# A third attention layer moved to the form that loads values, streams probabilities and scales rows on VectorE

**Profiler page.** One profiled execution on the slowest core, in us unless ns is written; L12 is line 12 of the kernel. 1 busy time (PEld: TensorE's weight loads), 2 busy tenths in 40 slices (PEclk: granted clock), 3 DMA queues, 4 the chain that ended last, 5 costly groups with the idle time before them and its releaser, 6 DMA issues. The chain is left out here.

```text
span 4102.3 us, 67430 instructions
## 1 busy us (share of the span) xinstructions
PE 3765.3 (92%) x22072; PEld 2983.9 (73%) x22072; DVE 1830.3 (45%) x5531; ACT 1711.9 (42%) x4345; POOL 380.5 (9%) x473
## 2 busy tenths in 40 slices
PE   6999999999879999999969999999999996888888
PEld 5878877787668888888747776777777775666666
DVE  3645464546335555555423233332332334455544
ACT  3544454445333333433324444444444442333333
POOL 1101110111011101111000000000000001111110
PEclk9999999999979999999979999999999998899989
DMA  5000000000030000000020000000000000000000
GB/s 172 4 11 13 14 4 11 14 14 3 18 104 8 4 12 12 12 12 10 3 77 7 9 7 11 7 7 13 7 7 13 7 1 23 15 12 12 19 14 5
DMA packets 69119, 74.83 MB, mean 18 GB/s; under 512 B 17536, under 2 KB 66560, under 8 KB 67840
## 3 DMA queue, kind: packets, MB, share of 16 engines
q1 hardware_dynamic: 68864, 71.42, 5.8%
HBM read 64.01 MB, written 7.40 MB: 17 GB/s over the span
## 5 line engine op out<-in xcount | busy, mean ns | idle before, releaser
L161 PE MATMUL l_bank<-l_xT,weights_of_layers_and 128*128 128x224 f32 x2816 | 625.3, 377 | 37.9 <-DMA weights_of_layers_and<-in_L_xattn_w_fused 12.8
L161 PEld LDWEIGHTS l_bank<-l_xT,weights_of_layers_and 128*128 128x128 f32 x2816 | 557.1, 203 | 69.8 <-DMA weights_of_layers_and<-in_L_xattn_w_fused 13.1
L313 PEld LDWEIGHTS l_bank<-identity,l_p 112*125 112x125 f32 (+1 forms) x2432 | 370.0, 181 | 194.5 <-issue 28.2
L335 PE MATMUL l_bank<-l_cv,l_pT 125*112 125x17 f32 (+2 forms) x3840 | 454.0, 251 | 55.0 <-ACT l_pT L377 53.3
L335 PEld LDWEIGHTS l_bank<-l_cv,l_pT 125*112 125x112 f32 x3840 | 429.9, 178 | 66.0 <-ACT l_pT L377 35.5
L370 ACT ACTIVATE l_p<-l_p,l_nm 112x375 f32<-112x375 f32 x384 | 233.1, 607 | 495.7 <-DVE l_nm L398 494.7
L303 PE MATMUL l_bank<-l_ckT,l_qz 128*112 128x375 f32 x1024 | 424.3, 498 | 4.5 <-DVE l_qz L1808 3.9
L313 PE MATMUL l_bank<-identity,l_p 112*125 112x112 f32 (+1 forms) x2432 | 389.4, 272 | 23.5 <-ACT l_p L366 15.0
L161 PE MATMUL l_bank<-l_cT,weights_of_layers_and 128*128 128x375 f32 x832 | 327.4, 525 | 22.2 <-ACT l_cT L2335 17.4
L161 PE MATMUL l_bank<-weights_of_layers_and,l_cT 128*125 128x256 f32 (+2 forms) x960 | 294.8, 446 | 0.1
L726 POOL TENSOR_TENSOR l_ve<-l_mv,eps 112x2 f32<-112x2 f32 (+1 forms) x89 | 17.5, 196 | 2692.9 <-DVE l_mv L720 2692.9
(11 more groups left out here) (253 smaller groups left out, 5815.8 us busy)
## 6 DMA issues: line engine op xcount, KB each, us to landing
l_cx<-in_ctx SPq DMA_DIRECT2D x32, 375.0 KB
l_cT<-in_ctx_turned SPq DMA_DIRECT2D x32, 375.0 KB, 3.5
x_after_layer<-l_z SPq DMA_DIRECT2D x24, 224.0 KB, 2.4
l_x<-x_after_layer SPq DMA_DIRECT2D x24, 224.0 KB, 2.7
weights_of_layers_and<-in_L_xattn_w_fused SPq DMA_DIRECT2D x1, 2048.0 KB, 9.8
weights_of_layers_and<-in_L_xattn_w_ff SPq DMA_DIRECT2D x1, 2048.0 KB, 12.2
weights_of_layers_and<-in_L_xattn_lin_W SPq DMA_DIRECT2D x2, 1024.0 KB, 10.1
weights_of_layers_and<-in_L_xattn_sa_wkv SPq DMA_DIRECT2D x1, 2048.0 KB, 15.5
```

What stands on the lines that cost most here:

```text
L161: last = pe.matmul(out, left, right, start=(k == 0), stop=(k == len(pairs) - 1))
L313: last = pe.transpose(bank[:ph.keys, g * T:(g + 1) * T], p[:, m % PD, g * ph.keys:(g + 1) * ph.keys], ident[:T, :T])
L335: last = pe.matmul(bank[:T, g * w:(g + 1) * w], pT[:ph.keys, m % PD, t * T:(t + 1) * T], ph.val(j, r, t), start=(t == 0), stop=(t == ph.ti ...
```

**Starting point.**

| what | value |
|---|---|
| time, median of 3 runs | 4100.5 us (4096.11 to 4104.27) |
| profiled execution | 4104.04 us, its span 4102.3 us, mean granted TensorE clock 0.95 |
| TensorE / VectorE / ScalarE / GpSimd busy in the span | 3765.3 / 1830.3 / 1711.9 / 380.5 us |
| 2130 to 3400 us, nearly all of the third layer | TensorE 1222.77, VectorE 395.16, ScalarE 598.47, GpSimd 48.26 us of 1270 |
| one turn, 2789.9 to 2948.6 us | TensorE 152.11, VectorE 48.92, ScalarE 75.06 us of 158.7 |
| first product with the context of that turn and of the next | starts at 2795.54 and 2956.36 us, 160.8 us apart |
| bias and maximum of one cross head, VectorE (L398) | 543 ns, and 83 ns for its accumulator |
| exponential of one cross head, ScalarE (L370) | 607 ns |
| copy of one context key tile, ScalarE (L2313, 128x375) | 479 ns |

**Computes.**

```python
NUM_HEADS, HEAD_DIM, SCALE = 16, 64, 64 ** -0.5
def attention(x, ctx, ng, nbv, ncg, ncb, wq, wkv, wo, bo, rel_emb):
    xn, cn = layer_norm(x, ng, nbv), layer_norm(ctx, ncg, ncb)
    q = xn @ wq                                  # 256 -> 16 x 64
    k, v = jnp.split(cn @ wkv, 2, axis=-1)
    q, k, v = heads(q), heads(k), heads(v)
    sim = (jnp.einsum('bhnd,bhmd->bhnm', q, k) + rel_pos_bias(rel_emb, n, m)) * SCALE
    out = jnp.einsum('bhnm,bhmd->bhnd', jax.nn.softmax(sim, axis=-1), v)
    return merged(out) @ wo + bo
y = x + attention(x, x, ...)                     # own attention: 112 keys
z = y + attention(y, context, ...)               # cross attention: 375 keys
```

**Patch.**

`Columns` and `Part`, which the first layer uses already, replace `Attention` and `Phase` in the third. The values are now the loaded operand (64 columns for a head) and the transposed probabilities stream past (112 columns); two heads write to the two halves of the rows of one bank. The output comes out turned, so `output_turned` goes. ScalarE's exponential sums its rows, VectorE inverts the sums and multiplies the probabilities by them ahead of their transposes; the columns of ones go. Transposes come three steps after the scores, values four. The first batch's context keys are copied by VectorE instead of ScalarE, and VectorE copies the outputs. The first context of the next turn is turned in cross steps 24 and 25, the second in the stretch between the phases, and the next turn's queries come in cross steps 31 to 34 instead of the ending.

```diff
-        v, cv = sb("v", T, PAIR, H, DH + 1), sb("cv", CP, CT, H, DH + 1)
+        v, cv = sb("v", T, PAIR, H, DH), sb("cv", CP, CT, H, DH)
-        OT = sb("OT", 128, HT, T)
+        OT = sb("OT", 128, PAIR, HT, T)
...
-            return [P.got(f"cv{j}{CT - 1}{h // 8}")] if h % 8 == 0 else []
+            return [P.got(f"cv{j}{CT - 1}{h // 8}")] if h % 8 == 1 else []
...
-        own = Phase("s", True, H, DH, q, lambda j, h: kT[:, h // 2, j * T:(j + 1) * T], lambda j, h, t: v[:, j, h, :], own_ready,
-                    bias=lambda r: biasS[:, r * G:(r + 1) * G, :], val_ready=own_values_ready)
-        cross = Phase("c", False, H, DH, q, lambda j, h: ckT[:, h // 2, :], lambda j, h, t: cv[:, t, h, :], cross_ready,
-                      bias=lambda h: biasC[:, h, :], val_ready=cross_values_ready)
+        own = Part("s", PAIR * H // G, DH, T, lambda k, g: q(own_at(k)[0], own_at(k)[1] * G + g), ...
+                   lambda k, g, t: v[:, own_at(k)[0], own_at(k)[1] * G + g, :], own_ready, own_values_ready,
+                   lambda k: (f"sO{own_at(k)[0]}{own_at(k)[1]}", 0), ..., grouped=True)
+        cross = Part("c", PAIR * H, DH, T, lambda k, g: q(*cross_at(k)), lambda k, g: ckT[:, cross_at(k)[1] // 2, :], ...
+                     lambda k: (f"cO{cross_at(k)[0]}{cross_at(k)[1] // 8}", cross_at(k)[1] % 8 // 2 * T), cross_out, bias=lambda k: biasC[:, cross_at(k)[1], :])
-        beside_own = {0: [("cT00", "act")], 1: [("cT01", "act")], 2: [("ck00", "act")], ...
-                      6: [("ck04", "act")], 7: [("ck05", "act")], 8: [("sOT00", "act"), ("sOT01", "act")], 9: [("ck06", "act"), ("y0", "dve")],
-                      10: [("ck07", "act"), ("cv000", "act")]}
+        beside_own = {8: [("y0", "dve"), ("ck06", "dve")], 9: [("ck07", "dve")], 10: [("cv000", "act")]}
+        for t in range(6):
+            beside_own[2 + t] = [(f"ck0{t}", "dve")]
+        chain = [("cv010", "act"), ("y1", "dve"), ("cv020", "act"), ("cv001", "act"), ("yT", "act"), ("cv011", "act"), ("cv021", "act"), ("cT10", "act"), ("cT11", "act")] \
+            + [(f"cq{t}", "act") for t in range(4)]
-        beside_cross = {0: [("cT10", "act")], 1: [("cT11", "act")], 11: [("cv100", "dve")], ...
-                        15: [("cOT00", "act")], 19: [("cv101", "dve")], 20: [("cOT01", "act"), ("cv111", "dve")], ...
-                        22: [("z0", "dve")], 30: [("xT", "act")]}
+        beside_cross = {11: [("cv100", "dve")], 12: [("cv110", "dve")], 13: [("cv120", "dve")],
+                        19: [("cv101", "dve")], 20: [("cv111", "dve")], 21: [("cv121", "dve")], 22: [("z0", "dve")], 24: [("cT00", "act")], 25: [("cT01", "act")], 30: [("xT", "act")],
+                        31: [("q0", "act")], 32: [("q1", "act")], 33: [("q2", "act")], 34: [("q3", "act")]}
-        ending = [("q0", "act"), ("q1", "act"), ("cOT10", "act"), ("cOT11", "act"), ("q2", "act"), ("q3", "act"), ("k0", "act"), ("z1", "dve")] ...
+        ending = [("k0", "act"), ("z1", "dve")] + ...
-        O = Ring(ctx, nc, "l2_output", banks[4:5], cross.output_jobs())
-        A = Attention(ctx, nc, "l2", [own, cross], banks[0:2], banks[2:4], P)
+        O = Ring(ctx, nc, "l2_output", banks[4:5], own.output_jobs() + cross.output_jobs())
+        A = Columns(ctx, nc, "l2", [own, cross], banks[0:2], banks[2:4], O, 3, LAG_VALUES, 4, 4)
...
@@ tensor
-            def output_turned(i, name, j, half, outputs):
...
-                product(pe, P.bank(name)[:T, 0:D], [(OT[:, t, :], wt[:, t, :]) for t in range(HT)]).then_inc(P.full.sem, 1)
+                product(pe, P.bank(name)[:T, 0:D], [(OT[:, j, t, :], wt[:, t, :]) for t in range(HT)]).then_inc(P.full.sem, 1)
...
@@ vector
+            def context_keys(i, t):
+                name = f"ck0{t}"
+                dve.wait_ge(P.full.sem, P.count_full(i, name))
+                dve.tensor_copy(ckT[:, t, :], P.bank(name)[:, 0:S2]).then_inc(P.emptier(name).sem, 1)
...
-                    elif s == 24:
+                    elif s == 14:
                         measure_x(i)
-                    elif s == 26:
+                    elif s == 16:
                         center(i, "x", batches(x), batches(xhat))
```

More of the change, by code:

```diff
@@ L593, in scale, with gpsimd @@
             eng.tensor_tensor(own, own, wide(self.rs[:r, c:c + ph.n], 2, ph.keys * ph.tiles), ALU.mult).then_inc(self.scaled[ph.scaled_by].sem, 1)
-    def gpsimd(self, pool, i, parts):
+    def gpsimd(self, pool, i, parts, between=None):
         for ph in parts:
@@ L599, in gpsimd @@
                 self.scale(pool, i, ph, k)
+                if between:
+                    between(k)
     def output(self, eng, i, ph, k, copy):
@@ L2029, in q, with own_at, cross_at @@
             return qz[:, h // 2, h % 2, j * T:(j + 1) * T]
+        OT_of = OT[:, :, :, :].rearrange("p j n t -> p j (n t)")
+        LAG_VALUES = 4
+        def own_at(k):
+            return k // (H // G), k % (H // G)
+        def cross_at(k):
+            return k // H, k % H
         def own_ready(k):
@@ L2034, in own_values_ready @@
         def own_values_ready(k):
-            j, r = own.at(k)
+            j, r = own_at(k)
             return [P.got_before(f"v{j}{r // 2}")] if r % 2 == 0 else []
         def cross_ready(k):
-            j, h = cross.at(k)
+            j, h = cross_at(k)
             return ([P.got(f"cq{h // 4}")] if j == 0 and h % 4 == 0 else []) + ([P.got(f"ck{j}{h // 2}")] if h % 2 == 0 else [])
         def cross_values_ready(k):
-            j, h = cross.at(k)
-            return [P.got(f"cv{j}{CT - 1}{h // 8}")] if h % 8 == 0 else []
@@ new lines, in cross_values_ready, with cross_out @@
+            return [P.got(f"cv{j}{CT - 1}{h // 8}")] if h % 8 == 1 else []
+        def cross_out(k):
+            j, h = cross_at(k)
+            return OT_of[:, j, h // 8 * 4 * T:(h // 8 + 1) * 4 * T]
+        own = Part("s", PAIR * H // G, DH, T, lambda k, g: q(own_at(k)[0], own_at(k)[1] * G + g),
+                   lambda k, g: kT[:, own_at(k)[1] * 2 + g // 2, own_at(k)[0] * T:(own_at(k)[0] + 1) * T],
+                   lambda k, g, t: v[:, own_at(k)[0], own_at(k)[1] * G + g, :], own_ready, own_values_ready,
+                   lambda k: (f"sO{own_at(k)[0]}{own_at(k)[1]}", 0), lambda k: OT_of[:, own_at(k)[0], own_at(k)[1] * 2 * T:(own_at(k)[1] + 1) * 2 * T],
+                   bias=lambda k: biasS[:, own_at(k)[1] * G:(own_at(k)[1] + 1) * G, :], grouped=True)
@@ L2059, in layer2 @@
         for t in range(HT):
             beside_cross[2 * t + 2] = [(f"ck1{t}", "act")] + beside_cross.get(2 * t + 2, [])
-        ending = [("q0", "act"), ("q1", "act"), ("cOT10", "act"), ("cOT11", "act"), ("q2", "act"), ("q3", "act"), ("k0", "act"), ("z1", "dve")] \
-            + [(f"k{t}", "act") for t in (1, 2, 3)] + [(f"v{j}{half}", "act") for j in range(PAIR) for half in range(2)]
+        ending = [("k0", "act"), ("z1", "dve")] + [(f"k{t}", "act") for t in (1, 2, 3)] + [(f"v{j}{half}", "act") for j in range(PAIR) for half in range(2)]
@@ L2064, in names @@
         def names(jobs):
             return [job for job, _ in jobs]
[L2067 to L2072, removed]
+        jobs = [job for s in range(own.items + LAG_VALUES) for job in beside_own.get(s, [])] + chain \
+            + [job for s in range(cross.items + LAG_VALUES) for job in beside_cross.get(s, [])] + ending
@@ L2073, in layer2 @@
+        before_c, before_x = (names(jobs)[:names(jobs).index(n)] for n in ("cT00", "xT"))
         P = Ring(ctx, nc, "l2_product", banks[5:8], jobs)
-        O = Ring(ctx, nc, "l2_output", banks[4:5], cross.output_jobs())
-        cross.ring = O
-        A = Attention(ctx, nc, "l2", [own, cross], banks[0:2], banks[2:4], P)
+        O = Ring(ctx, nc, "l2_output", banks[4:5], own.output_jobs() + cross.output_jobs())
+        A = Columns(ctx, nc, "l2", [own, cross], banks[0:2], banks[2:4], O, 3, LAG_VALUES, 4, 4)
@@ L2175, in context_keys @@
                 name = f"ck{j}{t}"
-                for sem, count in P.free(i, name, P.got(f"cT{j}{KT - 1}")):
+                for sem, count in P.free(i, name, P.got("cT11") if j else P.got_before("cT01")):
                     pe.wait_ge(sem, count)
@@ L2185, in context_values, with attend @@
                 product(pe, P.bank(name)[:CP, 0:512], [(cT[:, kt, n * CP:(n + 1) * CP], V["ckv"][:, kt, a:a + 512]) for kt in range(KT)]).then_inc(P.full.sem, 1)
-            def output_turned(i, name, j, half, outputs):
[L2188 to L2195, removed]
+            def attend(i, name, j, wt, *more):
                 for sem, count in P.free(i, name, *more):
                     pe.wait_ge(sem, count)
-                product(pe, P.bank(name)[:T, 0:D], [(OT[:, t, :], wt[:, t, :]) for t in range(HT)]).then_inc(P.full.sem, 1)
+                product(pe, P.bank(name)[:T, 0:D], [(OT[:, j, t, :], wt[:, t, :]) for t in range(HT)]).then_inc(P.full.sem, 1)
             def queries(i, t):
@@ L2214, in own_side @@
             def own_side(i, s):
-                if s in (0, 1):
```

(101 more changed lines are left out.)

37 lines of the change are left out of this document (16 added, 21 removed).

**After the run.** The kernel now needs 2.4% less time.

| what | before | after |
|---|---|---|
| time, median | 4100.27 us (4096.11 to 4104.27, 4 runs) | 4002.34 us (4000.44 to 4004.28, 4 runs) |
| ratio | | 0.9761, 95% interval 0.9744 to 0.9778 |
| span of the profiled execution | 4102.3 us | 3998.7 us |
| third layer, from its first load of x to its last store | 1310.9 us | 1212.6 us |
| one turn of it (the one shown), from own scores to own scores | 160.8 us | 150.1 us |

The third layer gives 98.3 us. It starts 5.2 us earlier in this profile although nothing ahead of it changed (over the eight profiles of this case it starts between 2093.7 and 2101.0 us), so the two spans are 103.6 us apart while the medians are 97.9 us apart. Of the 98.3 us, 3.3 us lie ahead of the first turn, 13.3 us in the last turn and 81.7 us in the seven turns ahead of that, 11.7 us each.

What follows compares the result with a forecast made beforehand. TensorE was taken to bound the third layer. Per turn, 3.2 (transposes) + 4 (values) + 6.5 (idle) + 1.5 (clock) - 3 (given back) = 12.2 us, 98 us in eight turns, giving 4003 us, range 3975 to 4045 us.

Steps and rivals of the forecast that it cites:

- Transposes of the outputs: Third layer, TensorE: the 32 output transposes a turn are removed, 3.2 us a turn less.
- The values: Third layer's value matmuls, two heads side by side: 0.2 us a pair, 3 us in 16 pairs, 1 us in own steps.
- Idle time and clock: TensorE's waits and slow matmuls each turn: 6.5 us idle and 1.5 us of clock fall away, about 3 us idle returns.
- the 3 us that were to stay: Own steps and turn's start: the chain through scaling and the single output bank leave about 3 us idle a turn.
- the smaller waits: TensorE's waits at the end of the cross steps: filled by the queries, counted within the 6.5 us of idle removed.
- The context's wait of 1.56 us: Turn's start: TensorE's wait for the turned context falls away with the context turned a turn ahead, within the 6.5 us idle.
- VectorE's scaling: Cross steps: scaling costs VectorE 0.42 us a head, about 1.25 us with its other work, under TensorE's 1.4.
- the way to a slower kernel that the prediction named: VectorE waits in order for each exponential: cross steps take 1.86 instead of 1.43 us, 138 us, kernel 4140 us; slower chance 0.05.

**Why the prediction came out right, and which of its steps did not.**

The prediction was 4003 us and the time 4002.3 us. The mechanism was right, work taken from the engine that bounds the layer, but that the total was hit is luck in part. The prediction summed one turn, 12.2 us, and took it eight times. The turn shown became 10.8 us shorter: the work taken from TensorE was worth more than forecast (8.0 to 8.6 us instead of 7.2), the idle time and the slow matmuls much less (1.6 to 1.8 us instead of 5), and the rest, some 0.4 to 1.2 us, is in none of the terms below. The other 12 of the 98.3 us came from places that the sum did not treat apart: 3.3 us ahead of the first turn, 2.5 us more in the last turn than in the one shown, and 6 us in the other six turns together, three of which were longer before (161.5 to 162.3 us from load to load) than the one that was read (160.8).

**The main cause.** TensorE bounds the third layer (154.3 of 160.8 us busy in the turn shown before), and the new form of the attention takes work from it: the values are loaded and the probabilities stream past, two heads at a time, and the outputs need no transposes. 145.0 us are left, 9.2 us less (what the low clock adds is counted in both), of the 10.8 us that this turn became shorter. But the whole gain is had only with the moves: the contexts turned ahead, the queries in the last cross steps, the first context keys copied by VectorE. With the new form alone the kernel took 4061.9 us, with the moves alone 4076.3 us, with both 4002.3 us: 37 and 22 us faster apart, 98 us together. With the new form alone TensorE waited 5.7 us at the start of a turn for ScalarE's copies of the context, where it had waited 3.9 us before the change (2.32 us for the first probabilities, 1.56 us for the context), and then ran at a mean granted clock of 0.56 for 6.7 us: ScalarE's item of four exponentials takes 1.5 us instead of 1.1, and the first transposes, which had filled part of that stretch, come a step later. The moves take the wait for the context away and leave one of 2.97 us for the first probabilities.

**Transposes of the outputs, forecast as 3.2 us a turn less.** Right: the 32 are gone from the trace, and in the turn shown before they took 3.3 us, about 0.1 us each.

**The values, forecast as 3 us less in 16 cross pairs and 1 us less in the own steps.** Mis-sized. Two cross heads take 2.82 us after and 3.08 before; with a key product beside them 4.08 instead of 4.38. That is 0.26 to 0.30 us a pair where 0.2 was forecast, 4.2 to 4.8 us in 16 pairs instead of 3. The own items gained almost nothing, 0.06 us each (3.17 instead of 3.23 us a step), 0.5 us instead of 1. With the two heads of a pair one after the other, instead of alternating, the kernel took 4036.4 us, 34 more: the alternation, not the smaller weight, makes the cross pair cheap (60 ns a matmul against 81). By the Trainium skill, TensorEngine Tiling (Array Packing), Key Properties, different tiles can execute weight loads and matmuls in parallel. The cross pairs agree with that, 60 ns against 81; the own items do not show it, 66 ns a matmul in both orders. The same place says that a change of the tiling mode drains TensorE; the trace agrees with 0.10 us more on the group ahead of each pair's values and 0.10 us more on the group behind it.

**Idle time and clock, forecast as 8 us away (6.5 us of waits and 1.5 us of slow matmuls) and 3 us back, so 5 us a turn.** This step failed, and the mis-sized term is the 3 us that were to stay. At the start of the turn shown, the loss (waits and low clock, against the same work as it runs later) was 6.0 us before and 5.2 us after (5.4 us at the start of the turn ahead of it); the smaller waits were 2.7 us and are 1.7 us. So 8.7 us stood there before and 6.9 us or a little more are left, at most 1.8 us less and not 5. The context's wait of 1.56 us fell away as forecast, but the chain of the first item took its place: maximum, exponentials, inverse and scaling, 2.97 us of waiting where the kernel before had 2.32, then a key product of 2.71 us at the low clock where 1.44 is its time at the upper level. What the prediction did not know of is a pause of ScalarE in that chain, 1.49 us long, behind its first exponential of the turn. It is in the same turn of the trace before too (1.22 us). With two of the next turn's four value products placed in that gap the kernel took 0.9684 of the time before, 32 us less than the change as made, and both the wait and the low clock were gone: that is what the start of the turns had still cost. And the queries in the last cross steps, which the prediction had filling the smaller waits, bring a new one of 1.03 us for ScalarE's copy of the tokens; they still pay, since with the queries alone put back at the end the kernel took 0.9823 of the time before instead of 0.9761. Of the smaller waits only 1.7 us had stood at the end of the cross steps and behind it (1.03, 0.24 and 0.41 us); the other 1.0 us (0.31 and 0.67) stood elsewhere.

**VectorE's scaling, forecast to lie under TensorE's step.** Right in the cross steps. Scaling takes 416 ns and the inverse 158, a cross step about 1.2 us with the bias and maximum (544 and 83 ns), where TensorE needs 1.41 us at the least. With one more scaling of the same size for each cross head, 107 us of work, the kernel took 17 us more. So the way to a slower kernel that the prediction named, each step held by VectorE's wait for the exponential, did not come: VectorE waits for it 11.0 us in all in 256 items, because it takes the next item's maximum while ScalarE works.

**What to carry to other kernels.**

Where one engine bounds a stretch and its work is cut, look at once at what its neighbours must now deliver at the points where the pipeline starts anew: two parts of a change that are worth 37 and 22 us alone were worth 98 us together, because one lengthened the waits that the other took away. Between 2250 and 3200 us TensorE waited 13.0 us for turned contexts in the kernel before, 42.7 us with the new form alone, and not at all with the moves. Price an idle gap on TensorE with the slow matmuls behind it; filling a gap of 3.0 us a turn with two value products that stood at the end of the turn shortened the turn by 5.0 us, from 149.9 to 144.8. A forecast that hits the total should still be checked term by term and turn by turn: here an overrated idle term was made up for by an underrated work term and by 12 us from outside the turn that was read.

**What the runs showed of the hardware that was not expected.**

**ScalarE pauses at the start of each turn that a loop's jump back enters.** The first seven turns are the body of a loop; the last stands behind it. In a turn entered by the jump, ScalarE's timeline after the change is

```profile
2884.24 0.39 ACT L627 ACTIVATE l_p<-l_p,l_nm 112x112 f32<-112x112 f32 x1 [2.11 <-DVE l_nm L661]
2884.54 0.19 ACT L627 ACTIVATION_READ_ACCUMULATOR l_p<-l_p,l_nm 112x1 f32 x1
2886.21 0.39 ACT L627 ACTIVATE l_p<-l_p,l_nm 112x112 f32<-112x112 f32 x1 [1.49 <-issue]
```

and in the last turn, which stands behind the loop and is entered without a jump,

```profile
3183.37 0.39 ACT L627 ACTIVATE l_p<-l_p,l_nm 112x112 f32<-112x112 f32 x1 [1.50 <-DVE l_nm L661]
3183.66 0.19 ACT L627 ACTIVATION_READ_ACCUMULATOR l_p<-l_p,l_nm 112x1 f32 x1
3183.76 0.37 ACT L627 ACTIVATE l_p<-l_p,l_nm 112x112 f32<-112x112 f32 x1
```

Without the pause TensorE waits less, and its clock stays up (the key product behind it takes 1.44 us):

```profile
3185.98 0.57 PE L546 MATMUL l_bank<-identity,l_p 112*112 112x112 f32 x4 [0.93 <-DVE l_p L593]
3186.38 0.95 PE L538 MATMUL l_bank<-l_kT,l_qz 128*112 128x112 f32 x8
3187.17 1.44 PE L161 MATMUL l_bank<-l_cT,weights_of_layers_and 128*128 128x375 f32 x4
```

The first turn, entered without a jump as well, shows a wait of 0.86 us. The last turn of the kernel before shows 0.38 us where a turn behind a jump shows 2.32. So the pause goes with about 2 us more of wait in each of the six turns between, and with the low clock. Not all of it is the 1.49 us: the turn's first exponential also starts 0.55 us after VectorE's maximum in the turn shown, 0.03 us after it in the last turn. In all eight profiles the six turns behind a jump have the pause (1.03 to 1.67 us in the kernel before and the changed one, 2.81 us at the most), and the first and the last turn have none. With the value products placed there it is still 1.14 to 1.41 us long, and TensorE does not wait.

That the jump is the cause is not shown; no run took it away. By the Trainium skill, Runtime: NRT & Kernel Launch, Instruction fetch mechanics, a taken branch to instructions that are not at hand waits for their fetch by DMA. The turns agree with that; the transfers do not settle it. In the changed kernel a packet of instructions starts about 2 us ahead of each pause (2882.67 us for the one from 2884.72 to 2886.21), in the kernel before none is recorded from 4 us ahead of a pause to its end.

**The order of two neighbours' matmuls mattered in the cross pairs and not in the own items.** Alternating gave 60 instead of 81 ns a matmul in the cross pairs (three tiles summed into one region), and nothing in the own items (66 ns in both orders, no sums). That the sums make the difference is not shown, as the number of keys in a matmul (125 and 112) differs as well; no run tells them apart.
